# Attention outputs divided in the projection's layout by transfers; both batches projected behind the last scores; batch 1 normalised at once

## The diff under test

Groups 0 to 6: after VectorE's copy of the raw outputs (`raw`), transfers store the four rows of sums, bring them back as a tile of 128 partitions for one reciprocal, store the reciprocals and spread them over 16 partitions a head (`den`), and pack the raw rows into the layout that the projection takes (`pk`, two tiles of 128 channels for each batch). GpSimd multiplies `pk` by `den`. Staging for the group after next is issued in two halves around these. The eighth group alone is turned, divided and turned back. Batch 0's first projections come ahead of the last products with the values, the others behind them, two tiles into one bank. The sum with x is kept in `xres`; the second layer norm is done in two halves of eight tiles, most of its scaling by ScalarE, and the rows go to HBM in two transfers for four tiles. The first stage's order of jobs changes too: the keys are cut at the end of the context.

```diff
-        oT = mid[:, :].rearrange("p (b g n) -> p b g n", b=NB, g=NG)
+        pk = mid[:, 0:NB * KT * S].rearrange("p (b k n) -> p b k n", b=NB, k=KT)
+        raw = mid[:, NB * KT * S:NB * KT * S + S]
+        den = mid[:, NB * KT * S + S:NB * KT * S + 2 * S]
+        xn2a = mid[:, NB * KT * S + 2 * S:NB * KT * S + 2 * S + QT * D].rearrange("p (t n) -> p t n", t=QT)
...
-        rows = flat[:, :].rearrange("p (t n) -> p t n", t=TT)
+        xn2b = flat[:, 0:QT * D].rearrange("p (t n) -> p t n", t=QT)
...
-            k = [[("k", b, m, n0, min(512, J - n0)) for n0 in range(0, J, 512)] for m in range(KT)]
+            k = [[("k", b, m, a, z - a) for (a, z) in ((0, M), (M, M + 512), (M + 512, J))] for m in range(KT)]
             v = [("v", b, t) for t in range(0, JT, 2)]
             flip = [[("t", b, q4, c) for c in range(KT)] for q4 in range(2)]
             if b == 0:
-                return ([("c", b)] + flip[0] + [q[0][0], v[0], k[0][0], v[1]] + flip[1]
-                        + [q[0][1], k[0][1], k[0][2], q[1][0], v[2], q[1][1], v[3], k[1][0], v[4], k[1][1], k[1][2]])
-            return ([("c", b)] + flip[0] + [q[0][0], k[0][0]] + flip[1]
-                    + [("n", 0), q[0][1], v[0], k[0][1], k[0][2], q[1][0], q[1][1], k[1][0], k[1][1], k[1][2], v[1], v[2], v[3], v[4],
+                return ([("c", b), k[0][0]] + flip[0] + [q[0][0], v[0], k[0][1], v[1]] + flip[1]
+                        + [q[0][1], k[0][2], q[1][0], k[1][0], v[2], k[1][1], v[3], q[1][1], v[4], k[1][2]])
+            return ([("c", b), k[0][0], k[1][0]] + flip[0] + [q[0][0], k[0][1]] + flip[1]
+                    + [("n", 0), q[0][1], v[0], k[0][2], q[1][0], q[1][1], k[1][1], k[1][2], v[1], v[2], v[3], v[4],
...
+        WTILES = [0, 2, 4, 6, 12, 14, 8, 10]
+        WBANK = [0, 1, 2, 3, 5, 2, 4, 3]
+        BACK = [1, 6]
+        FLIPPED = [0, 6, 5, 2, 0, 6, 4, 3]
...
+            def sums_away(g):
+                sp.wait_ge(raw_done, g + 1)
+                sp.dma_start(sums_d[g], raw[HD:P:VC, :]).then_inc(sums_out, 16)
+            def pack(g):
+                b, k, pa = g // NG, g % NG // 2, g % 2
+                for r in range(GH):
+                    at = GH * HD * pa + HD * r
+                    sp.dma_start(pk[at:at + HD, b, k, :], raw[VC * r:VC * r + HD, :]).then_inc(packed, 16)
+            def sums_back(g):
+                sp.wait_ge(sums_out, 16 * (g + 1))
+                sp.dma_start(sums_t[:, :], sums_d[g].rearrange("r (a n) -> (r a) n", n=GH * S // P)).then_inc(sums_in, 16)
+            def spread(g):
+                pa = g % 2
+                sp.wait_ge(recs_done, g + 1)
+                sp.dma_start(recs_d[g].rearrange("r (a n) -> (r a) n", n=GH * S // P), recs_t[:, :]).then_inc(recs_out, 16)
+                sp.wait_ge(recs_out, 16 * (g + 1))
+                if g >= 2:
+                    sp.wait_ge(scaled, g - 1)
+                for r in range(GH):
+                    at = GH * HD * pa + HD * r
+                    sp.dma_start(den[at:at + HD, :], recs_d[g, r, :].partition_broadcast(HD)).then_inc(den_in, 16)
             sp.wait_ge(lo_done, len(QK))
             shift_rows(0, 0)
             first_weights(range(0, 3))
-            for it in range(NG - 1):
...
+            for g in range(2 * NG - 1):
+                shift_rows((g + 1) % 2, g + 1)
+                sp.wait_ge(pv_done, (g + 1) * NSTEP + 2)
+                sums_away(g)
+                if g + 2 < 2 * NG:
+                    stage(g % 2, (g + 2) // NG, (g + 2) % NG // 2, range(0, NPROD // 2))
+                sums_back(g)
+                pack(g)
+                if g + 2 < 2 * NG:
+                    stage(g % 2, (g + 2) // NG, (g + 2) % NG // 2, range(NPROD // 2, NPROD))
+                spread(g)
+                if g == 0:
+                    first_weights(range(3, 6))
+                elif g == 2:
+                    first_weights(range(6, E))
+                elif g == 4:
                     second_weights(range(0, E_EARLY))
-                shift_rows(0, it * 2 + 2)
-                sp.wait_ge(pv_done, it * (2 * NSTEP) + 2 * NSTEP + 2)
-                stage(1, (it + 1) // 2, (it + 1) % 2)
-            shift_rows(1, 2 * NG - 1)
...
+            def rows_away(c, src):
+                sp.dma_start(rd[:, 4 * c:4 * c + 4, 0:D], src).then_inc(rows_sent, 16)
+                sp.dma_start(rd[:, 4 * c:4 * c + 4, D:2 * D], xres[:, 4 * c:4 * c + 4, :]).then_inc(rows_sent, 16)
+            for n, c in enumerate((0, 1, 3)):
+                sp.wait_ge(xn2s_done, 4 * n + 4)
+                rows_away(c, (xn2a if c < 2 else xn2b)[:, 4 * (c % 2):4 * (c % 2) + 4, :])
+            sp.wait_ge(xn2_done, 4)
+            rows_away(2, xn2b[:, 0:4, :])
...
+            def scale(g):
+                b, k, at = g // NG, g % NG // 2, GH * HD * (g % 2)
+                pool.wait_ge(v_in, min(g + 3, 2 * NG))
+                pool.wait_ge(packed, 16 * GH * (g + 1))
+                pool.wait_ge(den_in, 16 * GH * (g + 1))
+                nc.gpsimd.tensor_tensor(pk[at:at + GH * HD, b, k, :], pk[at:at + GH * HD, b, k, :], den[at:at + GH * HD, :],
+                                        ALU.mult).then_inc(scaled, 1)
+                pool.wait_ge(scaled, g + 1)
+            for g in range(2 * NG - 1):
+                if g + 2 < 2 * NG:
+                    pool.wait_ge(pv_done, (g + 1) * NSTEP + 2)
+                    load_v(g % 2, (g + 2) // NG, (g + 2) % NG // 2)
+                scale(g)
...
+            def take_raw(n, half):
+                if n == 0:
+                    act.wait_ge(sums_out, 16 * LAST)
+                    act.wait_ge(packed, 16 * GH * LAST)
+                    act.wait_ge(pv_upper, 1)
+                else:
+                    act.wait_ge(pv_done, 2 * NG * NSTEP + 2)
+                nc.scalar.copy(raw[:, 512 * half:512 * half + 512], o_ps[:, 512 * half:512 * half + 512]).then_inc(last_raw, 1)
+            def take_back(n, half):
+                act.wait_ge(back_ready, n + 1)
+                nc.scalar.copy(pk[GH * HD:P, 1, 1, 512 * half:512 * half + 512],
+                               bank(BACK[half])[GH * HD:P, :]).then_inc(back_done, 1)
+            def root2(n, t, w):
+                act.wait_ge(ve2_done, n + 1)
+                nc.scalar.activation(rstd[:, t:t + w], ve[:, t:t + w], ACT.Sqrt).then_inc(sqrt2_done, 1)
+            def normal(t):
+                nc.scalar.activation((xn2a if t < QT else xn2b)[:, t % QT, :], xres[:, t, :], ACT.Identity,
+                                     bias=shift2[:, t:t + 1], scale=rstd[:, t:t + 1]).then_inc(xn2s_done, 1)
+            def take_xt2(n):
+                act.wait_ge(xt2_ready, n + 1)
+                if n >= NXT:
+                    act.wait_ge(lg_ready, 2 * (n - NXT + 1))
+                nc.scalar.copy(xt2_sb[:, n % NXT, :], bank(FLIPPED[n])).then_inc(xt2_done, 1)
+            take_raw(0, 1)
+            take_raw(1, 0)
+            take_back(0, 1)
+            take_back(1, 0)
+            root2(0, 0, QT)
+            act.wait_ge(refined, 1)
+            for t in range(0, 4):
+                normal(t)
+            take_xt2(0)
+            for t in range(4, 6):
+                normal(t)
+            take_xt2(1)
+            for t in range(6, 8):
+                normal(t)
+            take_xt2(2)
+            take_xt2(3)
+            root2(1, QT, QT)
+            act.wait_ge(refined, 2)
+            for t in range(12, 16):
+                normal(t)
+            for n in range(4, 8):
+                take_xt2(n)
+            nc.scalar.activation(warm[:, 2:3], ones_b[0:1, 0:1], ACT.Exp)
...
+            def wout(n):
+                t, b = WTILES[n], WTILES[n] // QT
+                for i in range(2):
+                    at = (t % QT + i) * P
+                    for k in range(KT):
+                        last = nc.tensor.matmul(bank(WBANK[n])[:, i * D:(i + 1) * D], pk[:, b, k, at:at + P], wout_sb[:, k, :],
+                                                start=(k == 0), stop=(k == KT - 1))
+                last.then_inc(wo_ready, 1)
+            pe.wait_ge(exp_done, 2 * NG * NSTEP * GH + NST - 2)
+            pe.wait_ge(scaled, NG)
+            pe.wait_ge(w2_small, 32)
+            wout(0)
+            wout(1)
             for half in range(2):
                 values(1, NSTEP - 1, 2 * NG - 1, half)
-            pe.wait_ge(o_free, 2 * NG + 1)
...
-            def rows_out(t):
...
+            def xt2(n, tiles):
+                for i, t in enumerate(tiles):
+                    src = (xn2a if t < QT else xn2b)[:, t % QT, :]
+                    for k in range(KT):
+                        last = nc.tensor.transpose(bank(FLIPPED[n])[:, (i * KT + k) * P:(i * KT + k + 1) * P],
+                                                   src[:, k * P:(k + 1) * P], ident[:, :])
                 last.then_inc(xt2_ready, 1)
-            def logits(t):
...
+            def logits(n, tiles):
+                pe.wait_ge(xt2_done, n + 1)
+                for i, t in enumerate(tiles):
```

(188 more changed lines are left out.)

75 lines of the change are left out of this document (38 added, 37 removed).

## The computation

```python
# x [2,1024,256], mem [2,154,256]; 16 heads of 16; 8 experts, F = 512
y = layernorm(x)
q = y @ Wq;  k, v = split(concat(mem, y) @ Wkv)
dots = q k^T / 4, causal with an offset of 154
x = x + (softmax(dots) v) @ Wout + bout
y = layernorm(x)
probs = softmax(y @ Wg)                 # [2048, 8]
# each expert takes its 256 likeliest tokens; a token taken by none goes to its likeliest
w[t] = probs[t, e(t)]
x = x + w * (gelu(y @ W1[e]) @ W2[e])   # e = e(t)
```

## Where the time went without the edit

| what | value |
|---|---|
| time, median of 3 | 439.74 us (439.19 to 440.65) |
| profiled execution, its own time | 438.48 us |
| its span | 436.7 us |
| PE busy | 367.2 us (84%) |
| ACT busy | 257.0 us (59%) |
| DVE busy | 219.6 us (50%) |
| POOL busy | 101.6 us (23%) |
| mean DMA rate | 100 GB/s |
| ACT busy between 90 and 238 us (the attention groups) | 147.93 us of 148.00 |
| PE and DVE busy between 245 and 265 us | 16.39 and 16.07 us of 20.00 |

### Its profile

One profiled execution on the slowest core, in us unless ns is written; L12 is line 12 of the kernel. 1 busy time (PEld: TensorE's weight loads), 2 busy tenths in 40 slices (PEclk: granted clock), 3 DMA queues, 4 the chain that ended last, 5 costly groups with the idle time before them and its releaser, 6 DMA issues.

```text
span 436.7 us, 11158 instructions
## 1 busy us (share of the span) xinstructions
PE 367.2 (84%) x4287; PEld 236.7 (54%) x4288; DVE 219.6 (50%) x836; ACT 257.0 (59%) x362; POOL 101.6 (23%) x168
## 2 busy tenths in 40 slices
PE   3989998899999999999999789861119899999893
PEld 2556555345354535453545368760009788888793
DVE  5568983845363535353535498858888001011110
ACT  2248466799999999999999433340000353534430
POOL 4144689400000000000000000000000435555553
PEclk9999999899999999999999999965557999999998
DMA  8324985405450615063740003330000213131210
GB/s 273 100 73 139 271 266 157 143 4 151 153 158 5 193 62 159 15 206 112 225 152 4 0 1 135 140 113 0 1 0 2 71 48 101 51 100 51 90 46 27
DMA packets 30784, 43.60 MB, mean 100 GB/s; under 512 B 5456, under 2 KB 18694, under 8 KB 30729
## 3 DMA queue, kind: packets, MB, share of 16 engines
q1 hardware_dynamic: 27832, 36.24, 26.7%
q0 software_dynamic: 2560, 6.30, 4.8%
q10 hardware_dynamic: 337, 0.32, 0.2%
HBM read 30.76 MB, written 13.58 MB: 102 GB/s over the span
## 4 chain that ended last, share of the span: by engine, by line
PE 62%; DVE 19%; ACT 12%; issue 4%; DMA 2%; POOL 0%; POOLq 0%; ACTq 0%; DVEq 0%
PE ps L883 15%; PE ps L863 14%; ACT pbuf L714 9%; PE ps L1039 8%; PE ps L1049 8%; PE ps L848 5%; DVE v_st L1377 3%; PE ps L832 3%; PE ps L965 2%; DVE pbuf L1120 2%; DVE pbuf L1291 2%; DMA pbuf<-in_ctx 1%; PE ps L981 1%; ACT mid L759 1%; DMA mid<-token_rows,take_ix 1%
## 5 line engine op out<-in xcount | busy, mean ns | idle before, releaser
L714 ACT ACTIVATE pbuf<-ps 128x1024 f32<-128x1024 f32 (+3 forms) x192 | 169.1, 1032 | 4.1 <-PE ps L863 4.0
L1291 DVE SCALAR_TENSOR_TENSOR pbuf<-pbuf,seen 128x128 f32<-128x128 f32 (+2 forms) x288 | 72.7, 291 | 71.6 <-ACT pbuf L714 71.6
L863 PE MATMUL ps<-q_st,k_st 98*32 98x512 bf16 (+4 forms) x2048 | 102.1, 319 | 2.6 <-ACT pbuf L714 2.6
L883 PE MATMUL ps<-pbuf,v_st 128*32 128x512 f32 (+4 forms) x1024 | 98.2, 478 | 2.9 <-DVE pbuf L1291 2.8
L863 PEld LDWEIGHTS ps<-q_st,k_st 98*32 98x32 bf16 x2048 | 52.3, 96 | 69.3 <-issue 27.0
L1478 DVE SCALAR_TENSOR_TENSOR mid<-ps,slot_gate,mid 128x256 f32<-128x256 f32 x20 | 9.7, 484 | 81.2 <-PE ps L1049 81.2
L749 ACT COPY piece_f<-wts 128x1024 f32 x20 | 20.9, 1045 | 48.7 <-DVE more L1465 45.1
L1049 PE MATMUL ps<-wts,mid 128*128 x160 | 39.0, 387 | 4.7 <-ACT mid L759 3.9
L883 PEld LDWEIGHTS ps<-pbuf,v_st 128*32 128x32 f32 x1024 | 27.7, 110 | 27.9 <-issue 11.5
L1039 PE MATMUL ps<-mid,piece_f 128*128 128x128 f32 x320 | 39.1, 275 | 1.2 <-ACT mid L754 0.7
L1039 PEld LDWEIGHTS ps<-mid,piece_f 128*128 128x128 f32 x320 | 38.7, 192 | 2.6 <-ACT mid L754 1.0
(11 more groups left out here) (199 smaller groups left out, 419.5 us busy)
## 6 DMA issues: line engine op xcount, KB each, us to landing
wts<-in_L_ffn_W SPq DMA_DIRECT2D x16, 512.0 KB, 5.2
k_st<-k_cut SPq DMA_DIRECT2D x48, 147.2 KB, 3.0
q_st<-q_cut SPq DMA_DIRECT2D x48, 128.0 KB, 2.9
token_rows<-pbuf SPq DMA_DIRECT2D x4, 1024.0 KB, 4.3
q_cut<-wts SPq DMA_DIRECT2D x8, 384.0 KB, 3.1
k_cut<-wts SPq DMA_DIRECT2D x8, 384.0 KB, 3.6
xres<-in_x SPq DMA_DIRECT2D x4, 512.0 KB, 6.8
pbuf<-in_L_xattn_Wkv SPq DMA_DIRECT2D x1, 512.0 KB, 7.0
```

The lines of the kernel that those rows point to most:

```text
L714: nc.scalar.activation(pbuf[:, s % 2, r, c0:c1], st_ps[(s * GH + r) % NST][:, c0:c1], ACT.Exp, scale=SCALE).then_inc(exp_done, 1)
L863: last = nc.tensor.matmul(st_ps[(s * GH + r) % NST][c:c + 32, a:z], k_st[pa][:, r, t * P + c:t * P + c + 32], q_st[pa][:, r, q0 + a - c0:q ...
L883: last = nc.tensor.matmul(o_ps[32 * r:32 * r + 32, a:z], v_st[pa][:, t, r, :], pbuf[:, s % 2, r, a + dc:z + dc], start=(t == 0), stop=(t = ...
L1291: last = nc.vector.scalar_tensor_tensor(a, a, 3.0e38, seen[:, off:off + w], ALU.min, ALU.mult)
```

## Forecast, written ahead of the run

The prediction took VectorE to set the pace behind the last exponential: last logits at 275 us against 292.5 us, 17.5 us less, minus 1.5 us for waits, so 439.7 - 16 = 424 us, range 418 to 431 us.

## Measured

Run time went down by 2.9%.

The changed kernel takes 426.8 us (median of 4, 425.83 to 428.59) against 439.47 us (median of 4) for the kernel before: a ratio of 0.9713, 95% interval 0.9671 to 0.9755, so 12.7 us less.

A forecast was written before the change was run, and what follows sets the result against it.

The forecast's parts named there:

- VectorE's end: Behind the last exponential (244.1 us): VectorE's statistics, aggregates, sums, refinements, root, divisions and scalings were to end at 271.5 us.
- taken off for waits: Whole stretch to the last logits: 1.5 us of the 17.5 us gain deducted for waits between engines.
- the division would be hidden in the loop: Loop: seven groups divided by transfers and GpSimd while ScalarE works through its exponentials, off the path.
- The strongest danger named: Transfer queue: keys and queries of six staged groups each 3 us late, 18 us back, 442 us; held unlikely.
- Batch 1's projection: Behind the last exponential: after projections, last values and 3 us for the last group, it starts at about 254 us.
- The first four tiles' projection: Around the last exponential: four tiles take 3.5 us, of which 1.7 us overhang the last exponential.
- VectorE was expected to set the pace: From about 252.5 us: 14 us of statistics, aggregates and sums plus about 5 us more, to 271.5 us.
- the last turns, copies and logits add about 3.5 us: End of the stretch, after 271.5 us: these last steps add about 3.5 us, giving 275 us against 292.5 us.
- The first stage and the loop were taken as unchanged: Ahead of the last exponential: first stage expected unchanged, and the new stretch counted from the same 244.1 us.

## Review

### Why the prediction was right, and which of its steps was off

The main cause of the gain is that the turning to token rows, the division and the turning back of 16 tiles no longer stand behind the last exponential; seven of eight groups are divided while ScalarE is still at its exponentials. The stretch from the last exponential to the last router logits fell from 48.4 to 36.9 us, 11.5 of the 12.5 us by which the span fell. With that work left out of the kernel before and everything else kept, the stretch was 37.4 us and the kernel took 427.24 us (one run) against 440.37 us beside it.

Forecast were 424 us, 418 to 431; measured 426.8 us. The mechanism held, but the sum came near by errors that partly cancel. It put VectorE's end 27.4 us behind the last exponential, and it came after 25.8 us (268.3 after 242.5). It put 3.5 us from there to the last logits, and these were 11.1 us. That makes the stretch 6.0 us longer than summed; 1.5 us of this had been taken off for waits, and the exponentials' earlier end, which was not forecast and which no run explains, gave 1.6 us back: that is luck. Point by point:

- That the division would be hidden in the loop held. Taking transfers, reciprocals and multiplications out of the changed kernel left it at 428.26 us, no faster than with them (426.8 us, and 427.15 us when run again).
- The strongest danger named, staged keys coming late behind the new transfers, did not come about. A transfer of keys landed in 3.0 us at the median before and after, and TensorE waited for one once, 0.5 us, between 78 and 242 us.
- Batch 1's projection was expected about 10 us behind the last exponential; it began 11 us behind it (253.6 us after 242.5). The first four tiles' projection overhung the last exponential by 3.1 us and not by 1.7, as TensorE got to it only 0.6 us ahead of that end.
- VectorE was expected to set the pace for 19 us, from about 252.5 us on. It took 16.9 us (251.4 to 268.3) and was busy for 14.50 of them. Six statistics in a row took 1.98 us and eight aggregates 0.65 us, so 0.33 and 0.08 us each, and not the 428 and 182 ns of the kernel before: each still lasts 412 and 154 ns on average, but in a row they overlap.
- The step that failed is "the last turns, copies and logits add about 3.5 us", behind VectorE's last scaling. The tiles go in pairs: TensorE turns a pair, and makes its logits once ScalarE has copied the turned rows. From the fifth pair's turn at 267.7 us to the last logits at 279.4 us are 11.7 us, of which 11.1 us lie behind VectorE's last scaling at 268.3 us and 10.3 us behind ScalarE's at 269.1 us (the rows stand below). No row was given for the 3.5 us, and they are too few even at full clock: what TensorE still has to do from 267.7 us on is four turns and five pairs' logits, 4 x 0.59 + 5 x 0.88 = 6.8 us. TensorE takes pairs in order, and the four of batch 1 could not start before the second refinement, at 267.0 us. And it had half its clock there, where a turn takes 0.95 and a pair's logits 1.51 us: about 5 us more. With small matmuls put in that kept the clock up until the last turn, the four pairs took 8.24 us and the stretch 33.7 us.
- The first stage and the loop were taken as unchanged. In the profile the exponentials ended 1.6 us earlier, but over the profiles of kernels with this loop their end lies anywhere from 241.0 to 244.6 us, and putting the old order of the first stage back moved the median by 1.2 us, within the interval (428.34 against 427.15 us). That part is not explained.

The last scalings of VectorE and of ScalarE, from the timeline of the changed kernel, 240 to 270 us:

```profile
266.92 1.37 DVE L1274 TENSOR_SCALAR pbuf<-xres,mv,rstd 128x256 f32<-128x256 f32 x4
267.03 2.08 ACT L821 ACTIVATE pbuf<-xres,shift,rstd 128x256 f32<-128x256 f32 x4 [1.28 <-DVE shift L1512]
```

Of the other parts of the change, normalising batch 1 at once is not what gained: with batch 1 normalised in quarters again the stretch was 36.0 us, 0.9 us shorter, and the time 427.4 us, the same within its interval. Batch 0's half was not tried in quarters. The changed kernel still turns and divides the eighth group behind the last exponential (250.9 to about 253.6 us, 2.7 us) and loses about 5 us to the clock, and yet its stretch is no longer than the 37.4 us of the kernel before without any division, which itself lost about 1.5 us to the clock. So pairs in one bank, projections ahead of the last values and the shared scaling must give these back between them; that is argued from the two stretches, and no run took them apart.

### What to carry to other kernels

Work that hangs on each group's own result and not on the last one can be taken out of a serial tail into a loop that another engine bounds; price the loop's spare time of every engine and queue first, then count the tail anew, engine by engine and in program order. When the tail's last steps are short matmuls behind an engine's chain, give each of them its row and take their durations at half the clock as well as at full: here that was 5 of 37 us, and the kernel before already showed it in its last 5 us of logits. A finer division of the work ahead of a saturated engine moved only its first start here, by 1 us.

### What the runs showed of the hardware

TensorE's granted clock fell in the changed kernel at 265.6 us, with no idle time above 0.4 us in the 24 us ahead: TensorE was busy for 4.47 of 4.60 us up to there, first with 256-column matmuls to 260.7 us, then with transposes and the router's matmuls of 8 columns. With six small matmuls after each of three pairs and 24 more in the gap it stayed at full until 274 us, 30 us behind the last exponential and not 23. In the second profile of the same changed kernel it fell at 265.7 us, 24.7 us behind the last exponential, when TensorE had been idle for 1.4 us. A busy TensorE in the profile is thus no promise of full clock.

The same matters where a kernel warms the clock on purpose. In the kernel with batch 1 in quarters 90 small matmuls ahead of the experts took 7.54 us, with a granted clock of 0.70 between 326 and 336 us; in the first profile of the changed kernel the clock there was 1.00. The stretch behind its logits lasted 147.8 us against 144.8 us. The two windows, of the kernel with batch 1 in quarters and of the changed kernel:

```profile
326.00:336.00 10.00, 9.49 (x104) 9.29 (x104) 0.97 (x6) 1.75 (x3) 4.71 (x8) 0.70 0.26 73
```

```profile
325.50:335.50 10.00, 7.92 (x113) 7.33 (x112) 0.93 (x6) 3.32 (x5) 5.11 (x8) 1.00 0.27 73
```

It is no property of that kernel. The changed kernel once more, unaltered, had half the clock from 323.75 to 327 us, and its 90 matmuls took 6.33 us, with 145.1 us behind the logits.

Among the kernels with this tail it fell there in three profiles (these two and the one with the old order of the first stage). In all three TensorE had been busy just ahead, with matmuls of 48 columns; in the first profile of the changed kernel the same matmuls left it at full. It does not explain why the changed kernel's runs scatter (424.95 to 429.5 us beside one another): the profile of the kernel run once more is of the fastest of its four executions, and the two slowest had the highest mean clock (0.933 and 0.932 against its 0.927). That scatter stays open.

GpSimd's multiplication and one of VectorE's masks ran into each other. From the timeline of the changed kernel, 240 to 270 us, two masks and the multiplication between them:

```profile
241.73 0.29 DVE L1454 SCALAR_TENSOR_TENSOR pbuf<-pbuf,seen 128x128 f32<-128x128 f32 x1 [0.54 <-ACT pbuf L790]
...
242.33 2.35 POOL L667 TENSOR_TENSOR mid<-mid 64x1024 f32<-64x1024 f32 x1 [15.16 <-DMA mid<-reciprocals]
...
242.56 2.27 DVE L1454 SCALAR_TENSOR_TENSOR pbuf<-pbuf,seen 128x128 f32<-128x128 f32 x1 [0.54 <-ACT pbuf L790]
```

A mask that takes 0.29 us alone took 2.27 us, ending 0.15 us behind the multiplication. By the Trainium skill, "SBUF — State Buffer", section "Who interferes with whom", a VectorE instruction with two inputs from SBUF contends with a GpSimd instruction that reads SBUF, the contention is an exclusive lock, and the order of issue decides which of the two is blocked; the trace agrees, as the mask started 0.23 us behind the multiplication. Here the delay hid behind the projections that TensorE had at that moment (3.65 us from 241.94 us): in the second profile of the same kernel the multiplication started only when the last mask had ended, and the stretch was 36.9 us all the same. With the last products next in line it would, by an estimate from these rows, have lengthened the tail by 2 us.

The multiplication itself took 2.37 us for 1024 elements a partition. By the Trainium skill, "GPSIMD Engine Reference", section "3.1 Elementwise — side-by-side cycle accounting", such an operation takes about 2.6 cycles of 1.2 GHz an element, which makes an estimate of 2.2 us; the trace agrees within 7%.
